# Neighbour layer with two VectorE operations a tile and four buffers, projection stores of two nodes to a partition, clears and copies placed anew

## The diff under test

In the neighbour layer ScalarE makes relu(0.8 C) and then one exponential with the bias 0.2 of the source term (the factor that belongs to the destination drops out of the ratio); VectorE multiplies twice with the adjacency; four pairs of buffers, in the unused half of the adjacency buffers, take the place of two; the sums with ones go with 32 columns of weights to three groups of 32 partitions, and at the end of a half the reciprocals are spread over the partitions by TensorE and copied by ScalarE. In the projection a partition holds two neighbouring nodes, the stores go out once for two tiles with twice the contiguous bytes, rows in DRAM are padded, ScalarE copies v in place of VectorE, and one VectorE operation reads PSUM in place of a ScalarE copy and a subtraction. GpSimd's clears start after the neighbour layer, but for one that waits for the stores. The first copies of the dense attention are issued in another order. The diff without the semaphores' names:

```diff
@@ -72,10 +72,11 @@
             return ctx.enter_context(nc.semaphore(name))
-        q_parts = nc.dram_tensor("q_parts", (HD * 3, R), BF16, kind="Internal").ap()
-        k_parts = nc.dram_tensor("k_parts", (3 * HD, R), BF16, kind="Internal").ap()
-        V_EXTRA = (P * T - N) * HD
-        v_flat = nc.dram_tensor("v_flat", (1, R * HD + V_EXTRA), F32, kind="Internal").ap()
+        PAIRS = T // 2
+        R_PAD = PAIRS * 2 * P * P
+        q_parts = nc.dram_tensor("q_parts", (HD * 3, R_PAD), BF16, kind="Internal").ap()
+        k_parts = nc.dram_tensor("k_parts", (3 * HD, R_PAD), BF16, kind="Internal").ap()
+        v_flat = nc.dram_tensor("v_flat", (1, R_PAD * HD), F32, kind="Internal").ap()
         v_tiles = nc.dram_tensor("v_tiles", (HEADS, P * T * HD), F32, kind="Internal").ap()
         adj_t = nc.dram_tensor("adj_t", (NPAD, N), F32, kind="Internal").ap()
         max_rows = nc.dram_tensor("max_rows", (2, P * 32), BF16, kind="Internal").ap()
...
@@ -130,7 +131,7 @@
         psO = ctx.enter_context(nc.psum_tensor("psO", [P, 512], F32))
         aT = ring[:, 0:4 * BW].rearrange("p (r n) -> p r n", r=4)
-        gat_e = ring[:, 0:4 * HALF].rearrange("p (r n) -> p r n", r=4)
+        gat_e = [(big[:, 0, i, HALF:N], big[:, 1, i, HALF:N]) for i in range(BT)]
         hT = work[:, 0:NPAD]
         adst_rows = work[:, NPAD:2 * NPAD]
         hn = work[:, 2 * NPAD:3 * NPAD].rearrange("p (t f) -> p t f", f=P)
...
@@ -164,12 +165,10 @@
         w3_raw = work[:, 4224:4352]
         bigf = big[:, :, :, :].rearrange("p j t n -> p (j t n)")
-        scaled = [bigf[:, i * 1024:(i + 1) * 1024] for i in range(2)]
-        rest = [bigf[:, (2 + i) * 1024:(3 + i) * 1024] for i in range(2)]
-        v_out = [bigf[:, (4 + i) * 1024:(5 + i) * 1024] for i in range(2)]
-        parts = [bigf[:, 6144 + i * 1536:6144 + (i + 1) * 1536].bitcast(BF16).rearrange("p (a n) -> p a n", a=3)
-                 for i in range(4)]
-        zero_row = bigf[0:1, 6144 + 4 * 1536:6144 + 4 * 1536 + V_EXTRA]
+        rest = [bigf[:, i * 1024:(i + 1) * 1024] for i in range(2)]
+        v_out = [bigf[:, 2048 + i * 2048:2048 + (i + 1) * 2048].rearrange("p (e n) -> p e n", e=2) for i in range(2)]
+        parts = [bigf[:, 6144 + i * 3072:6144 + (i + 1) * 3072].bitcast(BF16)
+                 .rearrange("p (a h e c) -> p a h e c", a=3, h=HD, e=2) for i in range(4)]
         late = arena[:, BIG_W + W_AT:BIG_W + MEM_W + RING_W]
         TURNED_W = T * BW
...
@@ -318,6 +316,14 @@
             eng.sem_inc(passed, 1)
+        rec_rows = z[:, 0:4, :].rearrange("p t f -> p (t f)")
+        rec = z[:, 4:4 + 3 * 4, :].rearrange("p t f -> p (t f)")
+        SCALES = (0.5 * float(P) ** -0.5, 1.0)
+
+        def stores_of(j):
+
+            return 7 * 16 * ((PAIRS + 1 - j) // 2)
+
         def pair(j, u):
             return 2 * ((u + j) % 2)
...
@@ -429,29 +435,26 @@
                     sp.wait_ge(gp[0]["tr"], T * (NB - 1 + b))
                 else:
                     done = sum(tiles_of(u % NB) for u in range(s - 1))
-                    sp.wait_ge(gat_w, 3 * done)
+                    sp.wait_ge(gat_w, 2 * done)
                 load_adj(b, gat_in, half * HALF, (half + 1) * HALF)
-            sp.wait_ge(pj_zero, 1)
-            sp.dma_start(v_flat[0:1, R * HD:R * HD + V_EXTRA], zero_row).then_inc(pj_tail, 16)
-            for t in range(T):
-                r, j = rows_of(t), t % 2
-                at = t * P * P
+            for u in range(PAIRS):
+                t, j = 2 * u + 1, u % 2
+                r, at = P, u * 2 * P * P
                 for which, dst in ((0, q_parts), (1, k_parts)):
-                    sp.wait_ge(pj_dve, 4 * t + 2 * which + 2)
+                    sp.wait_ge(pj_dve, 4 * t + 3 + which)
                     for a in range(3):
-                        src = parts[2 * j + which][0:r, a, :].rearrange("p (h c) -> p h c", c=P)
+                        src = parts[2 * j + which][0:r, a, :, :, :].rearrange("p h e c -> p h (e c)")
                         view = dst.rearrange("(h a) r -> h a r", a=3)[:, a] if which == 0 else \
                             dst.rearrange("(a h) r -> a h r", a=3)[a]
-                        view = view[:, at:at + r * P].rearrange("h (p c) -> p h c", c=P)
+                        view = view[:, at:at + r * 2 * P].rearrange("h (p c) -> p h c", c=2 * P)
                         sp.dma_start(view, src).then_inc(pj_out[j], 16)
                 sp.wait_ge(pj_taken, t + 1)
-                sp.dma_start(v_flat[0, t * P * 1024:(t * P + r) * 1024].rearrange("(p n) -> p n", n=1024),
-                             v_out[j][0:r, :]).then_inc(pj_out[j], 16)
+                sp.dma_start(v_flat[0, at * HD:(at + r * 2 * P) * HD].rearrange("(p n) -> p n", n=2048),
+                             v_out[j][0:r, :, :].rearrange("p e n -> p (e n)")).then_inc(pj_out[j], 16)
             for j in range(2):
-                sp.wait_ge(pj_out[j], 7 * 16 * (T // 2))
-            sp.wait_ge(pj_tail, 16)
+                sp.wait_ge(pj_out[j], stores_of(j))
             for r in range(4):
                 sp.wait_ge(turned_out[r], 16 * turned_stores(NB * T + r))
             sp.wait_ge(at_clear, CLEARED)
...
@@ -582,14 +585,14 @@
             load_max(s0)
             load_rows(s0, range(MAIN.nt))
             load_max(s1)
+            load_exp(s0)
             tile_values(0, 0)
-            tile_values(1, 1)
-            load_exp(s0)
-            load_values(s0, True)
             load_tables(s0)
             maxima_out(s0)
+            tile_values(1, 1)
             load_max(s2)
             maxima_in(s0)
+            load_values(s0, True)
             block_of(MAIN, 0, None, True)
             with sp.Fori(1, MAIN.blocks - 1) as b:
                 block_of(MAIN, b, Step(MAIN, b - 1, LAST, 1))
...
@@ -745,16 +748,24 @@
                 r = rows_of(t)
                 if t == 0 and half:
                     pe.wait_ge(gat_div, HC)
-                for kind in range(2):
-                    pe.wait_ge(gat_w, 3 * s + 2 + kind)
+                slot = s % BT
+                pe.wait_ge(gat_w, 2 * s + 1)
+                for c in range(HC):
+                    w = min(CW, HALF - c * CW)
+                    pe.matmul(psS[32 * c:32 * c + 32, 0, 0:w], ones[0:r, 0:32], gat_e[slot][0][0:r, c * CW:c * CW + w],
+                              start=(t == 0), stop=(t == T - 1), skip_group_check=True)
+                pe.wait_ge(gat_w, 2 * s + 2)
+                for c in range(HC):
+                    w = min(CW, HALF - c * CW)
+                    mm = pe.matmul(psP[:, c, 0:w], hn[0:r, t, :], gat_e[slot][1][0:r, c * CW:c * CW + w],
+                                   start=(t == 0), stop=(t == T - 1), skip_group_check=True)
+                mm.then_inc(gat_mm, 1)
+                if t == T - 1:
                     for c in range(HC):
                         w = min(CW, HALF - c * CW)
-
-                        mm = pe.matmul((psS if kind == 0 else psP)[:, c, 0:w],
-                                       ones[0:r, :] if kind == 0 else hn[0:r, t, :],
-                                       gat_e[0:r, 2 * (s % 2) + kind, c * CW:c * CW + w],
-                                       start=(t == 0), stop=(t == T - 1), skip_group_check=True)
-                mm.then_inc(gat_mm, 1)
+                        pe.wait_ge(gat_rcp, HC * half + c + 1)
+                        pe.matmul(psS[:, 1 + c, 0:w], ident[32 * c:32 * c + 32, 32 * c:32 * c + 1].broadcast_to([32, P]),
+                                  rec_rows[32 * c:32 * c + 32, 0:w], start=True, stop=True).then_inc(gat_spread, 1)
             pe.wait_ge(gat_div, 2 * HC)
             for q in range(NB):
                 if q >= 4:
...
@@ -769,15 +780,18 @@
             pe.wait_ge(xt_kept, 2 * NB)
             for n in range(3 * T):
                 t, which = divmod(n, 3)
+                r = P
                 if t:
-                    pe.wait_ge(*((pj_taken, t) if which == 2 else (pj_act, 6 * (t - 1) + 3 * which + 2)))
+                    pe.wait_ge(*((pj_taken, t) if which == 2 else (pj_dve, 4 * (t - 1) + which + 1)))
                 bank = (psS[:, 0:2], psS[:, 2:4], psP[:, 0:2])[which]
+                at = t // 2 * 2 * P
+                nodes = xT[:, at:at + 2 * r].rearrange("f (p e) -> f e p", e=2)[:, t % 2, :]
                 for c in range(2):
-                    mm = pe.matmul(bank[:, c, :], xT[:, t * P:(t + 1) * P],
-                                   (wqT, wkT, wvT)[which][:, c * 512:(c + 1) * 512], start=True, stop=True)
+                    mm = pe.matmul(bank[0:r, c, :], nodes, (wqT, wkT, wvT)[which][:, c * 512:(c + 1) * 512], start=True,
+                                   stop=True)
                 mm.then_inc(pj_made, 1)
-            pe.wait_ge(pj_act, 6 * T)
+            pe.wait_ge(pj_act, 4 * T)
             pe.wait_ge(pj_taken, T)
             pe.wait_ge(at_clear, CLEARED)
             pe.sem_inc(exp_done[1], UNITS)
...
@@ -1018,39 +1032,62 @@
                     act.wait_ge(made, q + 1)
```

(125 more changed lines are left out.)

## What the kernel has to compute

```python
def _L1_gnn_ref(x, adj_matrix, weight, att_src, att_dst):
    H = x @ weight.T
    alpha_src = jnp.sum(H * att_src[0], axis=-1)
    alpha_dst = jnp.sum(H * att_dst[0], axis=-1)
    C = alpha_src[None, :] + alpha_dst[:, None]
    Tau = adj_matrix.T * jnp.exp(jnp.maximum(0.2 * C, C))
    att_weights = Tau / jnp.sum(Tau, axis=1, keepdims=True)
    Z = adj_matrix.T * att_weights @ H
    return Z

def _L2_gnn_ref(x, spatial_encoding, edge_encoding, Wq, Wk, Wv, Wo):
    h = Wq.shape[0] // d                      # 8
    q = (x @ Wq.T).reshape(d, n, h)           # d = 128 slices, n = 2708 nodes
    k = (x @ Wk.T).reshape(d, n, h)
    v = (x @ Wv.T).reshape(d, n, h)
    a = jnp.einsum('dnh,dmh->dnm', q, k) * scale
    a = a + spatial_encoding + edge_encoding  # both are adj
    a = jax.nn.softmax(a, axis=2)
    out = jnp.einsum('dnm,dmh->dnh', a, v)
    return out.reshape(n, h * d) @ Wo.T

x = _layernorm(x + _L0_gnn_ref(x, adj, L0_gnn_W, L0_gnn_b))
x = _layernorm(x + _L1_gnn_ref(x, adj, L1_gnn_weight, L1_gnn_att_src, L1_gnn_att_dst))
x = _layernorm(x + _L2_gnn_ref(x, adj, adj, L2_gnn_Wq, L2_gnn_Wk, L2_gnn_Wv, L2_gnn_Wo))
x = _layernorm(x + _L3_gnn_ref(x, adj, L3_gnn_W, L3_gnn_b))
```

## Baseline

| | before |
|---|---|
| median of three runs | 14429.65 us |
| lowest, highest | 14407.41, 14430.19 us |
| the profiled execution's own time | 14416.82 us |
| its span in the trace | 14415.0 us |
| TensorE busy | 13611.5 us (94%) |
| VectorE busy | 12612.7 us (87%) |
| ScalarE busy | 12348.9 us (86%) |
| GpSimd busy | 4823.7 us (33%) |

### Its profile

One profiled execution on the slowest core, in us unless ns is written; L12 is line 12 of the kernel. 1 busy time (PEld: TensorE's weight loads), 2 busy tenths in 40 slices (PEclk: granted clock), 3 DMA queues, 4 the chain that ended last, 5 costly groups with the idle time before them and its releaser, 6 DMA issues. The chain is left out here.

```text
span 14415.0 us, 290060 instructions
## 1 busy us (share of the span) xinstructions
PE 13611.5 (94%) x87478; PEld 5757.4 (40%) x87478; DVE 12612.7 (87%) x39755; ACT 12348.9 (86%) x14253; POOL 4823.7 (33%) x9237
## 2 busy tenths in 40 slices
PE   5779999999999999999999899999999999999998
PEld 3323333333333333333333333333334444444445
DVE  3779999998999998899999899999979999699995
ACT  1469999998999998899999899999979999699994
POOL 0013333333333333333333333333333333233331
PEclk8889999999999999999999999999989999799999
DMA  7263233333222222222222222222223333233334
GB/s 271 88 163 61 60 60 62 60 60 82 58 55 55 57 56 68 68 57 56 55 56 58 80 55 58 55 55 58 55 71 74 76 75 74 73 75 75 74 74 143
DMA packets 1250310, 1069.79 MB, mean 74 GB/s; under 512 B 854241, under 2 KB 1082609, under 8 KB 1242086
## 3 DMA queue, kind: packets, MB, share of 16 engines
q1 hardware_dynamic: 1250210, 1068.58, 29.0%
HBM read 974.25 MB, written 105.40 MB: 75 GB/s over the span
## 5 line engine op out<-in xcount | busy, mean ns | idle before, releaser
L1387 DVE CUSTOM_DVE_ANT_0 arena<-psP,arena 128x452 f32<-128x452 f32 (+3 forms) x16896 | 9967.5, 621 | 1201.2 <-PE psP L796 1048.8
L1082 ACT ACTIVATE arena<-psS 128x1024 f32<-128x1024 f32 (+1 forms) x8448 | 7649.8, 915 | 1013.0 <-PE psS L801 770.7
L796 PE MATMUL psP<-arena 72*128 72x452 bf16 (+1 forms) x16893 | 5560.1, 364 | 297.9 <-DVE part_max L1387 284.0
L801 PE MATMUL psS<-arena 75*128 75x512 bf16 (+1 forms) x16896 | 5310.6, 359 | 150.9 <-ACT psS L1060 91.4
L1060 ACT ACTIVATE psS<-arena 128x1024 f32<-128x1024 f32 (+1 forms) x4608 | 4272.2, 927 | 295.3 <-DMA arena<-adj_t 149.2
L833 PE MATMUL psO<-arena 128*32 128x512 f32 (+4 forms) x36864 | 4201.8, 528 | 0.4 <-ACT arena L1082 0.4
L796 PEld LDWEIGHTS psP<-arena 72*128 72x128 bf16 (+1 forms) x16893 | 1754.1, 106 | 4535.9 <-DVE part_max L1387 3400.8
L1207 POOL TENSOR_TENSOR arena<-arena 9x512 f32<-9x512 f32 (+1 forms) x2304 | 2621.9, 1138 | 184.7
L1404 DVE TENSOR_TENSOR psS<-psS,arena 128x512 f32<-128x512 f32 (+1 forms) x3840 | 2425.4, 632 | 97.4 <-PE psS L801 97.0
L801 PEld LDWEIGHTS psS<-arena 75*128 75x128 bf16 x16896 | 1649.6, 100 | 1240.5 <-ACT psS L1060 487.7
L823 PE MATMUL psS<-ident,arena 128*128 128x128 f32 (+1 forms) x14080 | 2135.1, 270 | 0.0
(11 more groups left out here) (130 smaller groups left out, 3005.6 us busy)
## 6 DMA issues: line engine op xcount, KB each, us to landing
arena<-k_parts SPq DMA_DIRECT2D x1536, 380.8 KB
arena<-q_parts SPq DMA_DIRECT2D x3072, 24.0 KB
arena<-v_tiles SPq DMA_DIRECT2D x768, 88.0 KB, 3.0
arena<-in_adj SPq DMA_DIRECT2D x20, 2708.0 KB, 12.4
arena<-in_adj SPq DMA_DIRECT2D x38, 1354.0 KB, 8.7
adj_t<-arena SPq DMA_DIRECT2D x105, 256.0 KB, 2.0
arena<-q_parts SPq DMA_DIRECT2D x1536, 15.5 KB
arena<-adj_t SPq DMA_DIRECT2D x15, 1536.0 KB
```

The source lines that it names most:

```text
L796: pe.matmul(psP[0:r, c % 3, 0:w], q_max[s.j][0:KQ, t * P:t * P + r], k_max[s.j][0:KQ, cc * CW:cc * CW + w], start=True, stop=True).then_in ...
L801: return pe.matmul(psS[:, pair(s.j, u) + x, 0:kind.w].rearrange("p (t n) -> p t n", t=kind.nt), k_exp[s.j][0:KQ + 3, c * P:(c + 1) * P], q ...
L1082: act.activation(probs[:, u, :, 0:w], psS[:, slot:slot + 2, 0:w], ACT.Exp, scale=2.0)\
L1387: dve.tensor_tensor_reduce(junk[0:r, c % 3, 0:w], psP[0:r, c % 3, 0:w], adj_rows[0:r, t, cc * CW:cc * CW + w], 1.0, LOWEST, ALU.add, ALU.m ...
```

## Measured

New time over old: 0.9904, so faster.

| | before | changed |
|---|---|---|
| median of seven runs | 14422.56 us | 14267.95 us |
| lowest, highest | 14388.63, 14454.27 us | 14242.44, 14323.38 us |
| the profiled execution's own time | 14416.82 us | 14297.89 us |
| its span in the trace | 14415.0 us | 14296.1 us |

The ratio of the mean times is 0.9904 (138 us), with a 95% interval of 0.9881 to 0.9927: faster by 0.7 to 1.2%.

A forecast was written before the change was run, and what follows sets the result against it. Buffer waits were taken to hold back the neighbour layer and stores to bind the projection, dense attention unchanged; savings of 82 + 49 + 8 + 3 = 142 us take 14429.65 to 14287 us, range 14250 to 14345 us.

The forecast's parts named there:

- The forecast for a step of the neighbour layer: Neighbour layer: a step falls from about 5.5 us to 3.4 us, saving 44 x 2.1 = 92 us.
- The price of 0.9 us: Neighbour layer, TensorE: three overlapping sums with 32 columns of weights take 0.9 us, putting TensorE at 3.3 us a step.
- the wait for the buffers would go: Neighbour layer: four pairs of buffers remove ScalarE's 131.8 us wait for TensorE; the fullest engine then sets the step.
- The 10 us that were to be given back at the ends of the halves: Neighbour layer: spread reciprocals and late loads return about 10 us of the 92 us, leaving 82 us.
- The loads behind the short block of rows: Neighbour layer: loads come late behind the short block; with the spread reciprocals this returns about 10 us.
- twice the bytes a packet should bring the stores to about 5.3 us a tile: Projection: longer packets cut the stores from 8.7 us to about 5.3 us for each of 22 tiles.
- the step of the prediction by which ScalarE, VectorE and TensorE would then bind near 6.1 us a tile: Projection: with faster stores the compute engines bind near 5 to 6.4 us; 6.1 us a tile saves 57 us.
- the 8 us that the prediction allowed for the last pair: Projection's end: the last pair of tiles drains its stores for some 8 us more.
- the net gain of the projection: Projection: 57 us saved by 6.1 us a tile, less some 8 us for the last pair, gives 49 us.
- The clears: Behind the projection: GpSimd's 8.73 us of clears leave the path, all but one; 8 us in the sum.
- The new order of the first copies: First copies of the dense attention: issuing them in another order brings perhaps 3 us.
- The strongest way to the other side: Dense attention: longer q and k rows delay loads; 768 heads losing 0.25 us each take 192 us, ending at 14480 us; slower 0.02.

## Review

### Why the prediction was right, and where a term was off

The main cause of the gain is the neighbour layer: it fell from 278.1 to 191.4 us, with steps of 3.36 us in place of about 5.5 us, and that is 86.7 of the 122.3 us that the stretches gained. The projection gave 30 us by longer packets, and the clears that left the path gave 10 us. Measured were 14267.95 us against a predicted 14287 us. The difference of the medians is 154.6 us, that of the means 138 us and that of the profiled executions 118.9 us; the prediction said 142 us. By the stretches the forecast was some 20 us too large, nearly all of it in the projection. That the median came out on the other side of it is the spread between executions, and so far luck.

The forecast for a step of the neighbour layer held. It was put at 3.4 us and TensorE at 3.3 us, with 0.9 us for the three sums; measured were 3.36 us, TensorE without a gap, and 0.88 us for the sums. The price of 0.9 us leaned on matmuls of the dense attention with 32 columns of weights, which overlap 4.6 at a time; but by those figures alone six instructions of 528 ns take 6 x 0.528 / 4.6 = 0.7 us, so the close hit on 0.88 is in part luck. The features behind the sums also took 2.48 us and not the 2.27 us that they take behind sums with 128 columns. The overlap carried much of the gain: with the sums put back to 128 columns, one after another, the step was 4.55 us and the stage 240.0 us. The Trainium skill, page "TensorEngine Tiling (Array Packing)", section "Theoretical Speedup", gives up to a factor of 4 for a dimension of at most 32; with three groups at work the trace has 2.28 / 0.88 = 2.6, and 2.28 / 1.09 = 2.1 when the longer time of the features is counted in.

That the wait for the buffers would go held too. With only the buffers of the changed kernel put back to two pairs (and ScalarE no longer a step ahead), a step took 4.36 us at the full clock and the stage 240.5 us; the chain of one pair over ScalarE, VectorE and TensorE then closes over two steps. With four pairs as the only change to the kernel before, the stage took 243.0 us, since VectorE with three operations is full at 4.69 us and TensorE with the sums in turn at 4.55 us. So no part brings the 87 us alone: with either the overlap or the buffers undone the stage stays near 240 us, as another limit of 4.4 to 4.7 us takes over. The remaining combination, overlap and four pairs with three VectorE operations, was not run; 3 x 1.57 = 4.7 us a step would bind there, an estimate. If that holds, only all three together let the step fall to 3.36 us. The 10 us that were to be given back at the ends of the halves were too many: 44 steps were to save 92 us, and the stage lost 87 us in all. The loads behind the short block of rows did not come late: before its products VectorE waited 18.3 us for ScalarE in the whole stage, 11.1 of it at the start, and never for a load.

The step that failed, in size, is "twice the bytes a packet should bring the stores to about 5.3 us a tile". No working stands with it. Less 1.4 us for v, 5.3 us leave 20 ns for a packet of 512 bytes on one of 16 engines, hardly more than the 19 ns of one of 256. And a tile stores 2.10 MB, and in 5.3 us that is 396 GB/s, more than even the long rows of v reach (about 370). The traces give two rates at full share: 213 GB/s with 256 bytes and 282 with 512, that is 16 x 256 / 213 = 19.2 ns and 16 x 512 / 282 = 29.0 ns for a packet on one of 16 engines. So a packet costs a fixed 9.4 ns and about 9.8 ns for each 256 bytes, an estimate by a line through two points. A pair of tiles moves 3.15 MB of q and k at 282 GB/s and 1.05 MB of v at about 370: 11.2 + 2.8 = 14.0 us, with 13.8 measured, 6.9 us a tile and not 5.3. So the DMA engines and not the compute engines bind the projection still, and the step of the prediction by which ScalarE, VectorE and TensorE would then bind near 6.1 us a tile was wrong: ScalarE waited 24.5 us for stores of v in this stage. The stores of two tiles at once also come later: the first is issued 14.5 us into the projection, in place of 7.6 us. That is about the 8 us that the prediction allowed for the last pair, at the other end of the stage. The sum 14.5 + 11 x 13.8 + 1.9 us until the last has landed is the 168.2 us that were measured. With 256-byte pieces and all else as in the changed kernel the projection took 206.4 us, more than the 198.4 us before. The prediction put the net gain of the projection at 49 us; it was 30.

On this the Trainium skill, page "DMA: Bandwidth & Descriptors", section "Why small descriptors are slow (HBM only)", names a fixed overhead for each packet, small against 256 bytes (3 cycles beside 8); the trace agrees that there is a fixed part, but it is as large as the time of 256 bytes. The same page of the Trainium skill, in its table "Specifications", has 512 bytes as the least transfer for the full line rate; here they reach 282 GB/s beside 370 for the long rows of v, and the measurement decides.

The clears: all but one left the path, 10.2 us against 8 predicted. The 8.2 us of GpSimd now lie under the layer norm, where VectorE's passes over 2816 elements a partition kept their 3.09 us. The new order of the first copies was to bring 3 us and brought 0.6. Before, two copies of v took 15.69 us to issue; now one copy of the dense attention's tables takes 14.40 us, at a DMA share of 0.81 and 0.83 in the stretch. That reads as the same wait for full queues in another place, which no run tested.

The strongest way to the other side did not come about: that longer rows of q and k in DRAM would make the loads inside the dense attention land later. The stretch from the first exponential to the end took 13480.8 us with padded rows and 13475.4 without them, 5.4 us more; but with padded rows and the short pieces it took 13449.4 us, and the kernel before with four pairs, rows not padded, took 13501.9 us. The spread is that of one execution to the next, and no cost of the padding shows in it.

### What to carry to other kernels

Where two buffers, one engine's count of operations and another engine's matmuls all stand near the same time a step, price each limit from the rows before choosing what to change: here a part was worth between 3 and 49 us, depending on which of the others was already gone. Sums with ones that went to three groups of 32 partitions took 0.88 us in place of 2.28 us and shortened the step by 1.19 us; that such matmuls overlap was there to read in another stage of the same trace, their price only roughly. Before pricing longer packets, look for two sizes of packet in the trace and take the cost as a fixed part and a part by bytes; a share of DMA time near 1 says that the queue is full, not that packets alone fill it. The trace before had two sizes: at 8.8 us a tile, 1.57 MB of q and k at 213 GB/s take 7.4 us, which leaves 1.4 us for 0.52 MB of v in rows of 4096 bytes, about 370 GB/s. A line through those two gives 276 GB/s for 512 bytes, an estimate; 282 were measured.

### What the runs showed of the hardware that was not expected

The fixed part of a packet, about 9.4 ns by the two rates of 213 and 282 GB/s, is as long as the time of another 256 bytes; doubling the packet brought 1.32 times the rate, not twice.

The stretch behind the first exponential runs the same instructions in all six kernels, and its length in their profiled executions was between 13449.4 and 13509.1 us, 0.4% apart, with TensorE's busy time between 12981 and 13038 us. The length follows TensorE: from the shortest to the longest it grows by 59.7 us and TensorE's busy time by 57.1 us, while VectorE's and ScalarE's stay within 7 us. It also goes with the granted clock of the whole execution, 0.973 in the shortest and 0.970 in the longest; of the seven runs of the changed kernel the fastest had 0.977 (14242.44 us) and the slowest 0.970 (14323.38 us). What makes the clock differ from one execution to the next stays open. The spread of the stretch is half as large as what the whole change brought in the traces, so the parts of this change could be told apart more surely by stretches of the trace than by the whole time.

Overlapped sums are not all gain: behind them the features' matmuls took 2.48 us, behind sums with 128 columns 2.27 us, 0.2 us a step. The cause was not tested.
